# Graph network kernel on one core: passes 4 and 5 form ten tiles of a span by products instead of nine, and SyncE fetches one tile a span row by row in passes 2, 4 and 5

## Chip, cores and metric

One core of a Trainium2 chip runs the whole kernel. The metric is the device time of one execution in microseconds (us). Before the change three runs took 10041.58, 10043.68 and 10048.95 us; the median, 10043.68 us, is the time that counts.

## What is computed

A graph of 6250 nodes with 64 features and 206250 edges (`src`, `dst`, sorted by `dst`) goes through four layers. Cut to what matters here:

```python
# layer 0 (attention), layer 2 (attention with edge features): passes 1 and 3
agg = segment_sum(alpha[:, :, None] * v[src], dst, num_segments=N)
# layer 1 (gated messages): pass 2
msgs = x_t[src] * mlp2(edge_attr_32) * dp_scale
aggregated = segment_sum(msgs, dst, num_segments=N)
# layer 3 (GIN, twice the same sum over edges): passes 4 and 5
agg = segment_sum(x[src], dst, num_segments=N)
```

Each layer walks over all edges, fetches a row of a node table for the `src` of every edge, and adds the rows up by `dst`. The last layer does it twice (with `x`, and with the second matrix's product), so there are five passes. The change is about how the rows `x[src]` of some edges are obtained in passes 2, 4 and 5.

## The kernel before, in words

**Tiles, groups, spans.** Edges are cut into tiles of 128 (one edge per partition), 1612 tiles; 8 tiles are a group (202 groups); 8 groups are a span (64 tiles, `SPAN = 8`), 25 spans and two groups at the end (`SPANS`, loop_spans L663). Nodes are cut into 49 blocks of 128 (`BLOCKS`), seven blocks per step (`STEP = 7`), so that seven steps of a span cover all blocks.

**Gathered tiles.** GpSimd (POOL) issues one indirect DMA per tile; it takes 128 rows of the table by the tile's `src` numbers. Pass 2 does so in gather_gated (L672 to L682), passes 4 and 5 in gather_gin (L691 to L705), passes 1 and 3 in gather (L715). In pass 2 the last 5 tiles of a span's group 7 are left out (`SOME = 5`), in passes 4 and 5 nine tiles (`WIDE = 9`): all of group 7, and the first tile of the next span's group 0. The rows land in `gin_rows`, four buffers of a group each; POOL may start group g when group g - 4 has been used (`message` in pass 2, `reduced` in passes 4 and 5; group 7's buffer is not used in passes 4 and 5, so that group 3 waits for group g - 8).

**Multiplied tiles.** The tiles left out are formed on TensorE (PE): a 128 x 128 matrix says which edge takes which node of a block, and it is multiplied by the block of the table in three bf16 parts (192 columns). Over 49 blocks this adds up to the rows of the edges. The steps are:

- SyncE (SP) loads the line of the edges' node codes, spread over all partitions (`line_all`, L610; in pass 2 `line_b`, L532).
- ScalarE (ACT) turns it into `block_of` (L623; pass 2 L890).
- For each block VectorE (DVE) compares `block_of` with the block's number (L1732; pass 2 L1617), and ACT does two of seven in passes 4 and 5 with two activations (L634 and L639). The results go into a ring of 14 slots (`RING`, slot at L571).
- PE multiplies each slot's nine tiles (L1388) and adds up in PSUM.
- At the end of a span ACT and DVE join the three parts (high L642, join L1735) into `dense`.

**Order in a span of passes 4 and 5.** PE: for r = 0 to 6, seven blocks (L1388), then the sums of gathered group r (gathered_group L1370, products on L1068); then the group of multiplied tiles. DVE: for each group the one-hot matrix (L1469) and the eight additions of the group before (L1487), then the comparisons for the step ahead; at r = 6 it does the first seven blocks of the next span, and then join (L1744 to L1753), so that join stands behind the wait for the next span's block numbers. ACT: its share of the comparisons, block_numbers of the next span, its share of that span's first step, high (L649 to L656).

**SyncE's queue.** It is in order. In passes 4 and 5 it held only the line of each span (dense_lines L604 to L613), asked for as soon as the line before it had been read. In pass 2 it loads the edge features of each group (load_edges L477 to L489), two groups ahead at most, and the line in the middle of a span (gated_dma L526 to L545). In passes 1 and 3 it reads eight node numbers into registers and issues eight loads of 128 rows with an address from a register (load_windows L518 to L521).

Of the kernel before, what the change touches and what calls it, by code (L numbers as in the profile page):

```python
# [24 lines left out]
P = 128  # L25
GROUP = 8
# [3 lines left out]
SPAN = 8  # L30
RING = 14
WIDE = 9
# [3 lines left out]
CHAIN2 = 4  # L36


def build_gnn(nc, x, src, dst, edge_attr_32, edge_attr_64,
# [70 lines left out]
    with ctx:  # L110
# [74 lines left out]
        def gathers(name):  # L185
# [12 lines left out]
        starts_in = sem("starts_in")  # L198
# [5 lines left out]
        parts_in = sem("parts_in")  # L204
# [3 lines left out]
        parts_back = sem("parts_back")  # L208
# [10 lines left out]
        normed = sem("normed")  # L219
        stored = sem("stored")  # L220

        K0 = sems("kv0", "xt_ps xt proj_ps proj table table_odd")
        O0 = sems("out0", "staged whole acc_ps den mixed mixed_ps mixed_t proj_ps added")
# [3 lines left out]
        O2 = sems("out2", "staged acc_ps den mixed")  # L227
# [15 lines left out]
        row_gathered = [sem(f"row_gathered{s}") for s in range(4)]  # L243
        dense_sems = sems("dense", "ids parts line block chosen distance picked mm high joined rows")
# [76 lines left out]
        assert at_ring + (RING - 2) * ED // 2 <= BIGW - NPAD  # L321
        edge_words = edge_t[:].rearrange("p u k f -> p (u k f)")
        zeros = edge_words[0:1].bitcast(bf16)[:, 0:6 * D]
        distance = edge_words[:, 3 * D:3 * D + ED // 2].bitcast(bf16).rearrange("p (k e) -> p k e", e=P)
        lane = window[:].rearrange("p u k f -> p (u k f)")[:, 0:1]
        number = window[:].rearrange("p u k f -> p (u k f)")[:, 1:1 + BLOCKS]
        dense = product[:].rearrange("p u k f -> p (u k) f")[:, 0:WIDE + 1, :]
        line_all = onehot_t[:].rearrange("p u k e -> p (u k) e")[:, 0:WIDE, :]
        block_of = message[:].rearrange("p u k f -> p (u k f)")[:, 0:WIDE * (P + 2) // 2].bitcast(bf16).rearrange(
            "p (k e) -> p k e", e=P + 2)[:, :, 0:P]  # L330
        dense_ps = psum[:, 2:7, 0:6 * D].rearrange("p b (q f) -> p b q f", f=3 * D)
        assert WIDE == 2 * 5 - 1
# [117 lines left out]
        LINES_OUT = 16 * 5  # L450
        STORED = 16 * CHUNKS
# [74 lines left out]
        def gated_dma(sp):  # L526
# [9 lines left out]
            def span(j, s):  # L536

                for r in range(SPAN):
                    load_edges(sp, B0, edge_attr_32, SPAN * j + r, r % 2)
                    if r == SPAN // 2 and not (isinstance(j, int) and j == SPANS - 1):  # L540
                        line(j + 1)
            line(0)
# [28 lines left out]
        def slot(t, s):  # L571

            n = (BLOCKS * s + t) % RING
            return chosen[:, n, :] if n < RING - 2 else chosen_last[n - RING + 2]
# [29 lines left out]
        def dense_lines(sp, G):  # L604
# [8 lines left out]
            loop_spans(sp, line)  # L613

        def dense_act(act, G):
# [11 lines left out]
            def pick(j, r, s):  # L627

                for t in range(STEP * r, STEP * (r + 1)):
                    if t % STEP in BY_ACT:  # L630
# [8 lines left out]
                        nc.scalar.activation(slot(t, s).rearrange("p (k e) -> p k e", e=P), distance, ACT.Relu,  # L639
# [19 lines left out]
            act.wait_ge(dense_sems["parts"], parts_of_pass(G))  # L659
# [12 lines left out]
        def gather_gated(pool):  # L672

            for g in range(GROUPS):
                if g >= SPAN // 2:
                    pool.wait_ge(B0["message"], g - SPAN // 2 + 1)
                for k in range(GROUP):
                    t = g * GROUP + k
                    if t < TILES and not (g < SPANS * SPAN and g % SPAN == SPAN - 1 and k >= GROUP - SOME):
# [4 lines left out]
        gated_each = [2 * GROUP, 2 * GROUP, 2 * GROUP, 2 * GROUP - SOME]  # L684
        gated_all = [SPANS * n + m for n, m in zip(gated_each, (GROUP, GROUP - (GROUPS * GROUP - TILES), 0, 0))]
# [5 lines left out]
        def gather_gin(pool, G, table):  # L691

            for g in range(GROUPS):
# [13 lines left out]
        def gin_landed(G, j, r):  # L707

            own = [(2 * GROUP - 1) * SPANS + GROUP, 2 * GROUP * SPANS + GROUP - (GROUPS * GROUP - TILES),
                   2 * GROUP * SPANS, GROUP * SPANS]  # L710
            before = gated_all[r % 4] + (0 if G is G0 else own[r % 4])
            each = [2 * GROUP - 1, 2 * GROUP, 2 * GROUP, GROUP][r % 4]
# [156 lines left out]
        def gated_act(act):  # L869
# [30 lines left out]
            def span(j, s):  # L900

                for r in range(SPAN):
# [5 lines left out]
                    hidden(SPAN * j + r + 1, (r + 1) % 2)  # L908
            features(0, 0)
# [451 lines left out]
        def gin_pe(pe, G):  # L1361
# [8 lines left out]
            def gathered_group(j, r, landed_now):  # L1370

                first_dense = r == 0 and not (isinstance(j, int) and j == 0)
                pe.wait_ge(row_gathered[r % 4], landed_now)
                group(SPAN * j + r, r % 2, lambda k: dense[:, GROUP, :] if first_dense and k == 0 else gin_rows[:, r % 4, k, :])

            def blocks(j, r, s):

                for t in range(STEP * r, STEP * (r + 1)):
# [4 lines left out]
                    if t == 0:  # L1383
                        for b in range((WIDE + 1) // 2):
                            nc.tensor.matmul(dense_ps[:, b].rearrange("p q f -> p (q f)"), zeros[:, 0:P], zeros,
                                             start=True, stop=False)
                    for q in range(WIDE):
                        mm = nc.tensor.matmul(dense_ps[:, q // 2, q % 2, :], slot(t, s)[:, q * P:(q + 1) * P],  # L1388
                                              parts_of[:, t, :], start=False, stop=t == BLOCKS - 1 and (q % 2 == 1 or q == WIDE - 1))
                    mm.then_inc(dense_sems["mm"], 1)  # L1390

            def span(j, s):

                for r in range(SPAN - 1):
                    blocks(j, r, s)
                    gathered_group(j, r, gin_landed(G, j, r))
# [5 lines left out]
            gathered_group(SPANS, 1, gin_landed(G, SPANS, 1) - 16 * (GROUPS * GROUP - TILES))  # L1402
# [53 lines left out]
        def quotients(dve, O, sums, i, to, eps):  # L1456
# [3 lines left out]
            nc.vector.tensor_scalar_add(chunk_d, sums[:, :, D:A], eps).then_inc(O["den"], 1)  # L1460
            dve.wait_ge(O["den"], 2 * i + 1)
            nc.vector.reciprocal(chunk_d, chunk_d).then_inc(O["den"], 1)
            dve.wait_ge(O["den"], 2 * i + 2)
# [33 lines left out]
        def mix_dve(dve, regs):  # L1497
# [66 lines left out]
            dve.wait_ge(parts_in, 16)  # L1564
# [32 lines left out]
        def gated_dve(dve, regs):  # L1597
# [51 lines left out]
            def span(j, s):  # L1649

                for r in range(SPAN):
# [531 lines left out]
```

## Time and profile before

| what | value |
|---|---|
| median of three runs | 10043.68 us |
| profiled execution, its own time | 10030.15 us |
| its span, first to last instruction | 10028.3 us |
| granted TensorE clock, mean | 0.867 |
| busy: PE / DVE / ACT / POOL | 77% / 69% / 31% / 72% |
| pass 2, first to last gather's start | 2377.1 to 4237.6 us |
| pass 4, first to last gather's start | 6456.7 to 8192.3 us |
| pass 5, first to last gather's start | 8233.8 to 9975.2 us |

A busy share alone doesn't say which engine sets the time. The chain of work that ended last does: it is followed back from the last instruction, at each step to what released it. "Issue" is time in which an engine waited for nothing that the profile shows. In the timelines the first number is the start, the second the length, both in us; in a list of groups, "mean" is that of one instruction in ns. SyncE's own instructions are marked SPq; a DMA_DIRECT2D there is the time it takes SyncE to issue a DMA, not that of the transfer.

### The profile page before, as it was taken

What the parts mean: (1) busy time and instruction counts of PE and PEld (TensorE: products, weight loads), DVE (VectorE), ACT (ScalarE), POOL (GpSimd) and SP (SyncE); (2) the same over time, 40 slices, a digit from 0 to 9 for tenths busy, and PEclk for the clock granted to TensorE, in tenths of its full rate; (3) what the DMA queues carried; (4) which work ended last, traced back from release to release, by engine and by line L of the source; (5) the groups of instructions that cost most, each with busy time, mean ns of one, the idle gap of its engine ahead of it and who ended that gap; (6) DMA issues with size and microseconds to landing.
All of it is one profiled execution on the core that took longest, in us unless ns stands there. A gap on an engine that the chain in (4) does not pass through costs nothing.

```text
span 10028.3 us, 208528 instructions
## 1 busy us (share of the span) xinstructions
PE 7740.5 (77%) x62918; PEld 6951.9 (69%) x62918; DVE 6910.1 (69%) x17234; ACT 3073.6 (31%) x3970; POOL 7185.3 (72%) x7644
## 2 busy tenths in 40 slices
PE   6777777757888888767777777688888878888887
PEld 5676676645666666666666666577777767777776
DVE  5777777756777777766666666777777767767767
ACT  2222222212111111131111111355555545555554
POOL 5777777754777777657777777577777767777775
PEclk7777777768999999978888888899999989999998
DMA  5333333312222222234444444211111111111111
GB/s 117 80 80 79 80 80 80 79 46 40 47 47 46 48 46 46 40 93 104 104 103 104 104 104 103 65 37 37 35 37 37 35 36 37 35 38 38 35 38 31
DMA packets 1227576, 619.22 MB, mean 62 GB/s; under 512 B 1067729, under 2 KB 1096355, under 8 KB 1226676
## 3 DMA queue, kind: packets, MB, share of 16 engines
q0 software_dynamic: 241248, 352.27, 16.2%
q1 hardware_dynamic: 985556, 257.15, 11.6%
q8 instruction: 424, 6.95, 0.3%
q14 instruction: 348, 2.85, 0.1%
HBM read 587.74 MB, written 24.85 MB: 61 GB/s over the span
## 4 chain that ended last, share of the span: by engine, by line
POOL 63%; issue 24%; PE 5%; DVE 4%; DMA 3%; ACT 1%; DVEq 0%; SPq 0%; ACTq 0%; POOLq 0%
POOL work L728 26%; POOL work L703 23%; POOL work L680 14%; PE psum L1068 1%; DMA work<-kv_table,src_idx 1%; PE psum L1388 1%; DVE big L1433 0%; ACT big L806 0%; PE psum L1089 0%; PE psum L1019 0%; PE psum L996 0%; DMA work<-x_table,src_idx 0%; DVE big L1487 0%; PE psum L1042 0%; DVE psum L1513 0%
## 5 line engine op out<-in xcount | busy, mean ns | idle before, releaser
L728 POOL DMA_INDIRECT work<-kv_table,src_idx x3224 | 3042.1, 944 | 1120.1 <-issue 1019.2
L1487 DVE TENSOR_TENSOR acc<-acc,psum 64x128 f32 (+1 forms) x4040 | 1135.7, 281 | 1065.1 <-PE psum L1068 833.5
L680 POOL DMA_INDIRECT work<-xt_table,src_idx x1487 | 1408.5, 947 | 491.2 <-issue 452.3
L1388 PE MATMUL psum<-big 128*128 128x192 bf16 x18918 | 1680.1, 251 | 1.1 <-issue 0.9
L1388 PEld LDWEIGHTS psum<-big 128*128 128x128 bf16 x18918 | 1594.0, 100 | 86.9 <-issue 80.0
L703 POOL DMA_INDIRECT work<-y_table,src_idx x1387 | 1319.9, 952 | 429.4 <-issue 420.3
L703 POOL DMA_INDIRECT work<-x_table,src_idx x1387 | 1314.1, 947 | 432.9 <-issue 419.0
L1068 PE MATMUL psum<-onehot,work 128*64 128x128 f32 x6464 | 924.2, 304 | 544.1 <-DMA work<-x_table,src_idx 191.4
L1469 DVE TENSOR_TENSOR onehot<-psum,dst_rel 128x1024 f32<-128x1024 f32 x1010 | 1224.2, 1212 | 116.9 <-issue 66.2
L1068 PEld LDWEIGHTS psum<-onehot,work 128*64 128x64 f32 x6464 | 815.7, 154 | 626.3 <-issue 419.5
L1487 DVE TENSOR_TENSOR big<-big,psum 64x128 f32 (+1 forms) x4040 | 1136.5, 281 | 28.4 <-DVE acc L1487 25.1
L1042 PEld LDWEIGHTS psum<-work,onehot_t 128*128 128x128 f32 x6464 | 969.1, 237 | 216.8 <-issue 214.4
L1042 PE MATMUL psum<-work,onehot_t 128*128 128x64 f32 x6464 | 996.9, 321 | 157.4 <-ACT onehot_t L925 141.8
L1732 DVE TENSOR_SCALAR big<-message 128x1152 bf16<-128x1152 bf16 x1576 | 1067.5, 737 | 0.2 <-DVE big L1769 0.2
L1048 PE MATMUL psum<-ident,onehot 128*128 128x128 f32 x3232 | 582.7, 339 | 478.5 <-DVE onehot L1469 460.6
L639 ACT ACTIVATE big<-edge_t,work 128x1152 bf16<-128x1152 bf16 x526 | 660.3, 1255 | 903.2 <-PE psum L1388 873.5
L1068 PE MATMUL psum<-onehot,message 128*64 128x128 f32 (+1 forms) x6464 | 832.4, 285 | 134.8 <-DVE big L1487 134.4
L1068 PEld LDWEIGHTS psum<-onehot,message 128*64 128x64 f32 (+1 forms) x6464 | 761.3, 146 | 220.2 <-DVE big L1487 176.0
L634 ACT ACTIVATE edge_t<-message,work 128x1152 bf16<-128x1152 bf16 x700 | 878.9, 1256 | 48.0 <-DVE big L1769 23.4
L1048 PEld LDWEIGHTS psum<-ident,onehot 128*128 128x128 f32 x3232 | 458.4, 173 | 589.5 <-DVE onehot L1469 522.1
L1089 PE MATMUL psum<-big,message 128*68 128x130 f32 x3232 | 607.7, 366 | 146.5 <-DVE big L1487 138.8
L1089 PEld LDWEIGHTS psum<-big,message 128*68 128x68 f32 x3232 | 551.6, 197 | 162.2 <-issue 156.9
(254 smaller groups left out, 9699.7 us busy)
## 6 DMA issues: line engine op xcount, KB each, us to landing
work<-q_table SPq DMA_DIRECT2D x3232, 32.0 KB
work<-kv_table,src_idx POOLq DMA_INDIRECT x3224
edge_in<-in_edge_attr_dram SPq DMA_DIRECT2D x201, 256.0 KB
onehot_t<-code_line SPq DMA_DIRECT2D x50, 576.0 KB
edge_in<-in_edge_attr_dram SPq DMA_DIRECT2D x201, 128.0 KB
work<-xt_table,src_idx POOLq DMA_INDIRECT x1487
work<-x_table,src_idx POOLq DMA_INDIRECT x1387
work<-y_table,src_idx POOLq DMA_INDIRECT x1387
```

Of the source, the lines that this page charges most:

```text
L634: nc.scalar.activation(distance, block_of, ACT.Abs, bias=number[:, t:t + 1], scale=-1.0).then_inc(dense_sems["distance"], 1)
L680: pool.indirect_dma_start(gin_rows[:, g % 4, k, :], None, xt_table, bass.IndirectOffsetOnAxis(src_idx[:, t:t + 1], 0)).then_inc(row_gather ...
L703: pool.indirect_dma_start(gin_rows[:, r % 4, k, :], None, table, bass.IndirectOffsetOnAxis(src_idx[:, t:t + 1], 0)).then_inc(row_gathered[ ...
L728: pool.indirect_dma_start(gathered_rows(u, width)[:, k, :], None, table, bass.IndirectOffsetOnAxis(src_idx[:, t:t + 1], 0)).then_inc(C["ga ...
L1042: last = nc.tensor.matmul(to[:, k * D:(k + 1) * D], onehot_t[:, u, k, :], window[:, u, k, :], start=True, stop=True)
L1048: last = nc.tensor.transpose(to[:, k // 4, k % 4 * P:(k % 4 + 1) * P], onehot[:, u, k, :], ident[:])
L1068: last = nc.tensor.matmul(to[0:width, k // 4, k % 4 * P:(k % 4 + 1) * P], of(k), onehot[:, u, k, :], start=True, stop=True)
L1089: last = nc.tensor.matmul(tile_sums(k)[0:A, :], message[:, u, k, :], coded[:, u, k, :], start=True, stop=True)
L1388: mm = nc.tensor.matmul(dense_ps[:, q // 2, q % 2, :], slot(t, s)[:, q * P:(q + 1) * P], parts_of[:, t, :], start=False, stop=t == BLOCKS ...
L1469: nc.vector.tensor_tensor(onehot[:, u, :, :], columns.unsqueeze(1).to_broadcast([P, GROUP, P]), dst_rel[:, bass.ds(g * GROUP, GROUP)].unsq ...
L1487: nc.vector.tensor_tensor(to, to, of(k)[0:width, 0:P], ALU.add).then_inc(C["added"], 1)
L1732: nc.vector.tensor_scalar(slot(t, s), block_of, float(t), None, ALU.is_equal).then_inc(dense_sems["chosen"], 1)
```

## The change

It does four things.

1. `WIDE` goes from 9 to 10: in passes 4 and 5 the first two tiles of the next span's group 0 are formed by products too. A slot is 1280 columns wide instead of 1152. The line is read as five pieces of 256 instead of nine of 128. Four slots of the ring move into the first part of `big`, where the table of pass 4 or 5 is written out from; DVE and ACT therefore wait for `stored` (the table's stores) before they write the first slot.
2. In spans 1 to 24 of passes 2, 4 and 5 the gather of tile 2 of group 1 is left out. SyncE loads the tile's 128 node numbers into one partition (`row_index`), reads them into 16 registers at a time, and issues one DMA per row of 64 numbers, 128 of them, into one of two buffers (`single_rows`). In pass 2 there are 16 rows after each group's edge load, and ACT copies the tile into its place in `gin_rows`; in passes 4 and 5 PE reads the buffer itself.
3. In passes 4 and 5 the line of span j + 1 is asked for behind the 128 rows of span j + 1 in SyncE's queue.
4. Several semaphores are merged into one (`lines_in`, `den`), and the counts that the waits compare with are adapted.

```diff
-WIDE = 9
+WIDE = 10
+LINES = 5
+BY_ROW = 1
+ROW_TILE = 2
...
-        chosen = big[:, at_ring:at_ring + (RING - 2) * ED // 2].bitcast(bf16).rearrange("p (n e) -> p n e", e=ED)
-        chosen_last = [edge_in[:].rearrange("p u k f -> p (u k f)")[:, 0:ED // 2].bitcast(bf16),
-                       window[:].rearrange("p u k f -> p (u k f)")[:, P:P + ED // 2].bitcast(bf16)]
+        chosen = big[:, at_ring:at_ring + (RING - 4) * ED // 2].bitcast(bf16).rearrange("p (n e) -> p n e", e=ED)
+        chosen_last = big[:, 0:4 * ED // 2].bitcast(bf16).rearrange("p (n e) -> p n e", e=ED)
...
+        def is_by_row(g, k):
+            return SPAN <= g < SPANS * SPAN and g % SPAN == BY_ROW and k == ROW_TILE
...
+        def row_numbers(sp, j, s):
+            sp.dma_start(row_index[:, s, :], src[bass.ds(((j * SPAN + BY_ROW) * GROUP + ROW_TILE) * P, P)]
+                         .rearrange("(a e) -> a e", a=1)).then_inc(lines_in, 16)
...
+        def fetch_rows(sp, landed_now, table, regs, s, part):
+            sp.load(regs, row_index[:, s, part * len(regs):(part + 1) * len(regs)])
+            for n in range(len(regs)):
+                at = part * len(regs) + n
+                row = sp.snap(regs[n], min_val=0, max_val=N - 1)
+                sp.dma_start(single_rows[at:at + 1, s, :], table[bass.ds(row, 1), :]).then_inc(landed_now[s], 16)
...
             def span(j, s):
+                last = isinstance(j, int) and j == SPANS - 1
+                first = isinstance(j, int) and j == 0
                 for r in range(SPAN):
                     load_edges(sp, B0, edge_attr_32, SPAN * j + r, r % 2)
-                    if r == SPAN // 2 and not (isinstance(j, int) and j == SPANS - 1):
+                    if r == SPAN // 2 and not last:
                         line(j + 1)
+                    if r == 0 and not last:
+                        if not (isinstance(j, int) and j < 2):
+                            sp.wait_ge(rows_put, j - 1)
+                        sp.wait_ge(lines_in, numbers_in(B0, j + 1))
+                        row_numbers(sp, j + 2, s)
...
+                    if not last:
+                        fetch_rows(sp, gated_rows_in, xt_table, regs, 1 - s, r)
...
+        def gin_dma(sp, G, table, regs):
...
+            def span(j, s):
+                if isinstance(j, int) and j == SPANS - 1:
+                    return
+                if not (isinstance(j, int) and j < 2):
+                    sp.wait_ge(G["reduced"], SPAN * (j - 1) + BY_ROW + 1)
+                sp.wait_ge(lines_in, numbers_in(G, j + 1))
+                row_numbers(sp, j + 2, s)
+                if isinstance(j, int) and j == 0:
+                    sp.wait_ge(stored, STORED if G is G0 else 2 * STORED)
+                for part in range(P // len(regs)):
+                    fetch_rows(sp, gin_rows_in, table, regs, 1 - s, part)
+                line(j + 1, 1 - s)
...
-            act.wait_ge(dense_sems["parts"], parts_of_pass(G))
+            act.wait_ge(dense_sems["chosen"], chosen_before(G) + 1)
+            act.wait_ge(stored, STORED if G is G0 else 2 * STORED)
             pick(0, 0, 0)
...
-                    if t < TILES and not (g > 0 and r == 0 and k == 0):
+                    if t < TILES and not is_by_row(g, k) and not (g > 0 and r == 0 and k < WIDE - GROUP):
...
+                    if r == BY_ROW - 1 and not (isinstance(j, int) and j == 0):
+                        act.wait_ge(gated_rows_in[s], rows_fetched(B0, j, s))
+                        act.wait_ge(B0["message"], SPAN * j + BY_ROW - SPAN // 2 + 1)
+                        nc.scalar.copy(gin_rows[:, BY_ROW, ROW_TILE, :], single_rows[:, s, :]).then_inc(rows_put, 1)
...
+                if by_row:
+                    pe.wait_ge(gin_rows_in[s], rows_fetched(G, j, s))
...
+                    if r == BY_ROW and not (isinstance(j, int) and j == 0):
+                        dve.wait_ge(rows_put, j)
...
             dve.wait_ge(dense_sems["parts"], parts_of_pass(G))
+            dve.wait_ge(stored, STORED if G is G0 else 2 * STORED)
             choose(0, 0, 0)
```

## Rows read from the trace of the kernel before

**Rows 1.** The page: the chain that ended last, by engine and by line.
```profile
POOL 63%; issue 24%; PE 5%; DVE 4%; DMA 3%; ACT 1%; DVEq 0%; SPq 0%; ACTq 0%; POOLq 0%
```
**Rows 2.** Gathers by line: count, ns min/median/max, first and last start.
```profile
L680 POOL DMA_INDIRECT work<-xt_table,src_idx x1487: 940/944/4116, 2377.1 to 4237.6; - x186
L703 POOL DMA_INDIRECT work<-x_table,src_idx x1387: 940/944/4117, 6456.7 to 8192.3; - x199
L703 POOL DMA_INDIRECT work<-y_table,src_idx x1387: 940/944/4192, 8233.8 to 9975.2; - x199
```
**Rows 3.** Waits in 7000 to 7700 us: total us, times, longest.
```profile
POOL work L703 <- issue: 169.7, 557, 0.3
PE psum L1068 <- DMA work<-x_table,src_idx: 73.9, 36, 2.9
POOL work L703 <- PE psum L1068: 1.2, 4, 0.3
```
**Rows 4.** Timeline of PE around the turn of a span in pass 4.
```profile
7014.07 3.55 PE L1068 MATMUL psum<-onehot,work 128*64 128x128 f32 x16 [2.81 <-DMA work<-x_table,src_idx]
7020.84 3.58 PE L1068 MATMUL psum<-onehot,work 128*64 128x128 f32 x16 [3.22 <-DVE big L1487]
7025.86 5.37 PE L1388 MATMUL psum<-big 128*128 128x192 bf16 x63
7031.16 1.96 PE L1068 MATMUL psum<-onehot,work 128*64 128x128 f32 x16
7033.06 3.89 PE L1388 MATMUL psum<-big 128*128 128x192 bf16 x45
7062.84 1.96 PE L1068 MATMUL psum<-onehot,work 128*64 128x128 f32 x16 [2.72 <-DMA work<-x_table,src_idx]
```
**Rows 5.** Busy us in stretches of 70 us: length, PE, PEld, DVE, ACT, POOL, clock, DMA share.
```profile
7000.00:7070.00 70.00, 59.38 (x607) 55.76 (x605) 51.18 (x114) 36.99 (x30) 52.84 (x56) 0.95 0.18 37
sum 490.00, PE 412.34 PEld 383.94 DVE 349.26 ACT 264.00 POOL 370.37; mean PE 58.91 PEld 54.85 DVE 49.89 ACT 37.71 POOL 52.91
```
**Rows 6.** Lines that make the slots: DVE in passes 4, 5 and in pass 2; ACT.
```profile
L1732 DVE TENSOR_SCALAR big<-message x1576: 730/735/756, 6472.1 to 9951.2; 128x1152 bf16<-128x1152 bf16 x197
L1617 DVE TENSOR_SCALAR big<-work x1225: 464/469/490, 2393.3 to 4207.9; 128x640 bf16<-128x640 bf16 x175
L634 ACT ACTIVATE edge_t<-message,work x700: 1254/1255/1259, 6472.0 to 9939.6; 128x1152 bf16<-128x1152 bf16 x175
```
**Rows 7.** SyncE's window loads with register addresses: a burst of eight, and the lines' instructions.
```profile
201.37 4.01 SPq L521 DMA_DIRECT2D work<-q_table  x8
L520 SPq FUSED_REGOPS  x3232: 44/44/60, 104.0 to 6377.8; - x191
L521 SPq DMA_DIRECT2D work<-q_table x3232: 332/333/3094, 104.2 to 6377.9; - x191
L518 SPq TENSOR_LOAD <-starts x404: 521/525/733, 103.3 to 6373.3; - x135
```
**Rows 8.** SyncE's DMAs of one row: the end of `src`, two lines of 128 numbers.
```profile
12.19 0.23 SPq L1777 DMA_DIRECT2D acc<-in_src_dram  x1
L1787 SPq DMA_DIRECT2D part_line<-onehot_t x1: 250/250/250, 39.3 to 39.3; - x1
29.87 9.40 SPq L1786 DMA_DIRECT2D part_line<-onehot_t  x1
```
**Rows 9.** SyncE's other work in pass 2 and its line in passes 4 and 5.
```profile
L484 SPq DMA_DIRECT2D edge_in<-in_edge_attr_dram x402: 367/383/582, 2375.9 to 6362.0; - x134
L484 SPq FUSED_REGOPS  x372: 52/55/66, 2507.0 to 6350.1; - x186
L610 SPq DMA_DIRECT2D onehot_t<-code_line x50: 332/338/506, 6454.9 to 9816.6; - x50
```
**Rows 10.** What SyncE waited for over the span: total us, times, longest.
```profile
SPq L610 <- ACT message L623: 3131.0, 48, 69.9
SPq L484 <- PE psum L1248: 1696.6, 199, 12.8
```

More of the change, by code:

```diff
@@ L243, in build_gnn @@
         row_gathered = [sem(f"row_gathered{s}") for s in range(4)]
+        gated_rows_in = [sem(f"gated_rows_in{s}") for s in range(2)]
+        gin_rows_in = [sem(f"gin_rows_in{s}") for s in range(2)]
+        rows_put = sem("rows_put")
         dense_sems = sems("dense", "ids parts line block chosen distance picked mm high joined rows")
@@ L612, in line @@
                                  "(a e) -> a e", a=1).to_broadcast([P, ED])).then_inc(dense_sems["line"], 16)
-            loop_spans(sp, line)
+            def span(j, s):
[10 more added lines that the diff above has]
+                line(j + 1, 1 - s)
+            sp.wait_ge(lines_in, numbers_in(G, 0))
+            row_numbers(sp, 1, 1)
+            line(0, 0)
+            loop_spans(sp, span)
         def dense_act(act, G):
@@ L638, in pick @@
                             act.wait_ge(dense_sems["mm"], BLOCKS * (turn_of(G) + j) + t - RING + 1)
-                        nc.scalar.activation(slot(t, s).rearrange("p (k e) -> p k e", e=P), distance, ACT.Relu,
+                        nc.scalar.activation(slot(t, s).rearrange("p (k e) -> p k e", k=LINES), distance, ACT.Relu,
                                              bias=number[:, 1:2], scale=-1.0).then_inc(dense_sems["picked"], 1)
@@ L678, in gather_gated @@
                     t = g * GROUP + k
-                    if t < TILES and not (g < SPANS * SPAN and g % SPAN == SPAN - 1 and k >= GROUP - SOME):
+                    if t < TILES and not is_by_row(g, k) and not (
+                            g < SPANS * SPAN and g % SPAN == SPAN - 1 and k >= GROUP - SOME):
                         pool.indirect_dma_start(gin_rows[:, g % 4, k, :], None, xt_table,
@@ L707, in gin_landed @@
         def gin_landed(G, j, r):
[L709 removed]
+            own = [(3 * GROUP - WIDE) * SPANS + GROUP, (2 * GROUP - 1) * SPANS + 1 + GROUP - (GROUPS * GROUP - TILES),
                    2 * GROUP * SPANS, GROUP * SPANS]
             before = gated_all[r % 4] + (0 if G is G0 else own[r % 4])
[L712 removed]
+            each = [3 * GROUP - WIDE, 2 * GROUP - 1, 2 * GROUP, GROUP][r % 4]
             return 16 * (before + each * j + GROUP * (r // 4 + 1))
@@ L1368, in group, with gathered_group, rows_at @@
                 reduce(G, u, bank[0], D, rows)
-            def gathered_group(j, r, landed_now):
-                first_dense = r == 0 and not (isinstance(j, int) and j == 0)
+            def gathered_group(j, r, landed_now, s=None):
+                later = not (isinstance(j, int) and j == 0)
+                by_row = later and r == BY_ROW and s is not None
+                def rows_at(k):
+                    if later and r == 0 and k < WIDE - GROUP:
+                        return dense[:, GROUP + k, :]
+                    if by_row and k == ROW_TILE:
+                        return single_rows[:, s, :]
+                    return gin_rows[:, r % 4, k, :]
                 pe.wait_ge(row_gathered[r % 4], landed_now)
-                group(SPAN * j + r, r % 2, lambda k: dense[:, GROUP, :] if first_dense and k == 0 else gin_rows[:, r % 4, k, :])
+                if by_row:
+                    pe.wait_ge(gin_rows_in[s], rows_fetched(G, j, s))
+                group(SPAN * j + r, r % 2, rows_at)
             def blocks(j, r, s):
@@ L1383, in blocks @@
                     if t == 0:
-                        for b in range((WIDE + 1) // 2):
+                        for b in range(WIDE // 2):
                             nc.tensor.matmul(dense_ps[:, b].rearrange("p q f -> p (q f)"), zeros[:, 0:P], zeros,
@@ L1459, in quotients @@
                 dve.wait_ge(O["mixed_ps"] if O is O0 else O["mixed"], i)
[L1460 to L1463, printed above, removed]
+            turn = 2 * i if O is O0 else 2 * (CHUNKS + i)
+            nc.vector.tensor_scalar_add(chunk_d, sums[:, :, D:A], eps).then_inc(den, 1)
+            dve.wait_ge(den, turn + 1)
+            nc.vector.reciprocal(chunk_d, chunk_d).then_inc(den, 1)
+            dve.wait_ge(den, turn + 2)
             nc.vector.tensor_tensor(heads(to), heads(sums[:, :, 0:D]), chunk_d.unsqueeze(3).to_broadcast([P, CHUNK, H, DH]),
```

78 lines of the change are left out of this document (47 added, 31 removed).

## Prediction

> **What bounds the kernel now.** I read the chain of waits first: 63% of it is POOL's work and most of the 24% called issue are the pauses between POOL's instructions [rows 1]. The gathers by line then give POOL's pace: pass 4 starts 1387 gathers in 6456.7 to 8192.3 us, (8192.3 - 6456.7) / 1386 = 1.252 us each; pass 5 gives 1.256, pass 2 (4237.6 - 2377.1) / 1486 = 1.252 [rows 2]. In 700 us of pass 4 POOL waited for another engine for only 1.2 us, while PE waited 73.9 us for gathered rows [rows 3]. So in passes 2, 4 and 5 POOL issues without a break and a gather removed is worth 1.25 us, until another engine is slower. POOL's time per span is 55 x 1.25 = 68.7 us in passes 4 and 5, and 59 x 1.25 = 73.7 us in pass 2. PE is the engine that could take over: it is busy 58.9 of 70 us [rows 5]. SyncE is nearly idle: in passes 4 and 5 it waited 3131 us for 48 lines [rows 10].
>
> **Gathers removed.** The second tile of group 0 goes in groups 8, 16 to 200, 25 of them per pass 4 or 5; the tile fetched by row goes in spans 1 to 24, 24 of them in each of three passes: 2 x 25 + 3 x 24 = 122 gathers, 122 x 1.25 = 152 us. The last of each of passes 4 and 5 (group 200) does not count: there the end is set by PE's chain behind group 198. That leaves 120 x 1.25 = **150 us** (60 in each of passes 4 and 5, 30 in pass 2). POOL's new pace is 66.2 us a span in passes 4 and 5, and 72.4 in pass 2.
>
> **PE, passes 4 and 5.** 63 products take 7031.16 - 7025.86 = 5.30 us, 84 ns each; a group's sums 7033.06 - 7031.16 = 1.90 us [rows 4]. The change adds 49 products a span, 4.1 us. Two bounds for PE's new time per span. As a chain without any wait for rows: 7 x (5.30 + 0.59 + 1.90) = 54.5 us, plus the turn of a span from the end of group 6 (7017.62) to the next blocks (7025.86), 8.2 us: 62.8 us [rows 4]. From the shares: 58.9 busy + 4.1 + what it idles for reasons other than gathers, (70 - 58.9) - 7.4 = 3.7 us: 66.7 us [rows 3, 5]. POOL's 66.2 lies near the upper bound. I take the chain's, since in the stretch shown PE catches up with POOL within the span (it waits for rows again at 7062.84), but book 2.5 us per pass for spans where it does not, 5 in all.
>
> **DVE and ACT.** A comparison of 640 columns takes 0.469 us, one of 1152 0.735 [rows 6]: 0.52 ns a column, so 1280 take 0.80, and 35 a span add 2.3 us to 49.9 busy of 70 [rows 5]. ACT's 28 wide activations add at most 28 x 1.255 x 128/1152 = 3.9 us to 37.7. Both stay below 66: nothing, hidden behind POOL; without that cover they would lie in PE's chain only at the turn, some 1.5 us a span. The wait for `stored` ahead of the first slot costs nothing, because POOL waits for the same stores and then needs 10 us for group 0. The merged semaphores move no work. ACT's copy of a tile in pass 2 is 64 columns wide, once a span: hidden.
>
> **SyncE, the price that decides.** Each row costs a register operation, a move and a DMA. The window loads of passes 1 and 3 have this very form, and a burst of eight takes 4.01 us, (4.01 - 0.33) / 7 = 0.526 us each, 0.333 of it the DMA itself and 0.193 the rest [rows 7]. These move 128 rows each. A DMA of one row took 0.23 and 0.25 us [rows 8], with a fixed address. The row fetches are of one row with an address from a register: between 0.193 + 0.232 = 0.425 and 0.526 us. I take p = 0.193 + 0.25 = **0.443 us**, since the shape is that of the single rows. Reading eight registers takes 0.52 us, 0.55 with its pause [rows 7]; sixteen take between 0.55 (one instruction, no dearer) and 1.1 us (twice that); I take 0.83. Per span of passes 4 and 5: 128 x 0.443 + 8 x 0.83 + about 1.3 for the line, the numbers and waits (0.34 and its registers each [rows 9]) = **64.6 us**. Per span of pass 2 also eight edge loads at 0.38 + 0.06 + 0.13 = 0.57 [rows 9]: 64.6 + 4.6 = **69.2 us**. Both are under POOL's 66.2 and 72.4, with 1.6 and 3.2 us to spare. That is thin: with both prices at their upper ends they are 77.4 and 82.0.
>
> What is queued behind SyncE's rows: in pass 2 the edge loads. They are asked for two groups ahead, and SyncE now waits 8.5 us of each 9.2 us step for leave to load [rows 10]; a delay by 16 rows (8 us) fits in two steps. In passes 4 and 5 it is the line. Before, it was asked for a whole span early; now SyncE asks for line 1 about 65 us after the pass began, and ACT wants it when the comparisons of span 0 are done, near 48 gathers or 60 us. With its landing (estimated at 4 us) the line is about 9 us late. Behind ACT's block numbers stand DVE's next comparisons and join, and behind these PE's next blocks. The cover is POOL's lead of four groups: group 8's sums ended at 7033.1; in the new order POOL needs them 6 + 7 + 8 + 8 gathers after 7012, at 7048, 15 us later [rows 4]. So the late line costs nothing as long as SyncE is not slower than POOL by more than (15 - 9) / 24 = 0.3 us a span: the threshold is about 66.5 us in passes 4 and 5, and some 72.4 in pass 2. Without this cover each us of SyncE over it costs 24 us a pass.
>
> A rule of the Trainium skill speaks against my price: "DMA: Bandwidth & Descriptors", section on why a DMA increments its semaphore by 16, says that a DMA from SyncE that runs on fewer than 16 engines has its sequencer write the rest of the increments itself. By that rule a one-row transfer has more to do at issue than a wide one and would not be cheaper than 0.526; the sum would be rival A's. Rows 8 are shorter than rows 7 all the same, so I keep 0.443.
>
> **Sum.** -150 + 5 = -145 us against the profiled execution's 10030.15, that is 9885. The median of the runs stands 13.5 us above that execution; so I forecast 10043.7 - 145 = **9899 us**.
>
> **Rivals.**
> A. SyncE becomes the bound, *slower*. A row costs the window loads' 0.526 us. SyncE's span is 128 x 0.526 + 6.6 + 1.3 = 75.2 us in passes 4 and 5 and 79.8 in pass 2. Each pass 4 or 5: (75.2 - 66.5) x 24 - 60 = +149; pass 2: (79.8 - 72.4) x 24 - 30 = +148; together +446, 10490 us; with register reads at 0.55 (8 x 0.28 x 24 x 3 = 161 less) still +285, 10330. It decides from about p = 0.477, where the gain is zero; beyond that each 0.01 us costs 9216 rows x 0.01 = 92 us. For: the same instructions, address from a register, and up to 16 registers a load. Against: rows 8.
> B. SyncE just above POOL, a part of the gain: p = 0.46 to 0.475 or dear register reads. At p = 0.47: 68.1 and 72.7 us, 2 x (38 - 60) + (7 - 30) = -67, 9977 us.
> C. PE becomes the bound in passes 4 and 5. At its upper bound 66.7 the loss is 2 x 12 us, 9911; at 68.7 both passes stand as before and only pass 2's 30 us are left, 10014. For: rows 5; the turn of a span runs with sums of 3.55 us instead of 1.96 [rows 4], at the lower clock. Against: the chain's 62.8.
> D. Rows of one partition queue up in the DMA hardware, and SyncE is held at the issue. For: once a single-row DMA behind a big one was held for 9.4 us [rows 8]. Against: bursts of eight keep an even pace [rows 7]. At 0.6 us a row: 128 x (0.6 - 0.526) x 24 x 3 = 680 us more than A, 11170.
> That the gathers are not removed can be excluded by the code.
>
> **Chances.** Forecast as it stands 0.58 (own range 9880 to 9935), B 0.13, C 0.07, A 0.15, D 0.04, within 0.2% for other reasons 0.03. 0.2% (20 us) is about what a measurement of this kernel can tell from no change. Faster: 0.58 + 0.12 + 0.07 = 0.77; same 0.04; slower 0.19. Leaving out A and D, the range goes from 9880 to 10080.
>
> **What would show it.** Right: SyncE's single-row DMAs near 0.25 us and 0.44 us apart; 1338 gathers in each of passes 4 and 5, still 1.25 us apart; passes 60 us shorter, pass 2 30 us; POOL's waits near nothing; the comparison at 0.80 us. Wrong by A or B: ACT's block numbers wait for the line in every span, PE waits for block numbers or slots, POOL for PE's sums, and SyncE no longer waits for anything. Wrong by C: POOL waits for PE's sums while the line is early. The prediction fails outright if a row costs 0.48 us or more.

## The result and the profile after

The changed kernel takes 9980.18 us (median; 9973.91 to 9981.89) against 10043.78 us of the kernel before in the same comparison: a ratio of 0.9939, 95% interval 0.9928 to 0.9951. It is faster, by 64 us or 0.6%; forecast were 145 us, and 9980 lies inside the range of 9880 to 10080. So the sign was right and less than half of the gain came (the interval of the ratio excludes 1).

The chain that ended last (the page, by engine and by line) now has an engine in it that was absent in [rows 1]:

```profile
POOL 40%; issue 25%; SPq 24%; PE 5%; DVE 3%; DMA 2%; ACT 1%; DVEq 0%; ACTq 0%; POOLq 0%
POOL work L797 26%; SPq L559 16%; POOL work L749 14%; SPq L555 5%; SPq L558 3%; DMA work<-kv_table,src_idx 1%; PE psum L1472 1%; PE psum L1141 1%; PE psum L1162 1%; PE psum L1115 0%; DVE big L1517 0%; PE psum L1069 0%; ACT big L875 0%; PE psum L1092 0%; PE psum L1121 0%
```

24% of the span is SyncE's own work: L559 is the DMA of one row, L555 the read into registers, L558 the register operation per row. POOL's share fell from 63% to 40%, and its gathers of passes 4 and 5 (L772) are not in the chain at all: in these two passes the chain runs along SyncE's queue.

The gathers by line (count, ns min/median/max, first and last start), to be read beside [rows 2]:

```profile
L749 POOL DMA_INDIRECT work<-xt_table,src_idx x1463: 940/944/4111, 2377.1 to 4208.2; - x183
...
L772 POOL DMA_INDIRECT work<-x_table,src_idx x1338: 938/944/4100, 6429.4 to 8152.1; - x192
L772 POOL DMA_INDIRECT work<-y_table,src_idx x1338: 938/944/4182, 8207.6 to 9913.2; - x192
```

The counts are those forecast, and a gather still takes 0.944 us. The pace tells the passes apart. In pass 2 it is (4208.2 - 2377.1) / 1462 = 1.252 us as before, and the pass's gathers end 29.4 us sooner. In pass 4 it is 1722.7 / 1337 = 1.288, in pass 5 1705.6 / 1337 = 1.276: POOL is held up. From the first gather to the first of the next pass, or to the end of the span:

| | pass 4 | pass 5 |
|---|---|---|
| before | 1777.1 | 1794.5 |
| full change | 1778.2 | 1772.1 |
| difference | +1.1 | -22.4 |
| forecast | -57.5 | -57.5 |

Pass 2 gave its 30 us, pass 5 gave 22 of 57 and pass 4 nothing. The sum, -29 + 1 - 22 = -50, is close to the difference of the two spans (10028.3 - 9979.7 = 48.6); pass 3 gave 2 us back. The medians differ by 64: the profiled execution before was a quick one (10030.15 us), the one after the slowest of its four (9981.89).

Who waited for whom over the whole span (total us, times, longest), first two engines, then SyncE's queue, to be read beside [rows 3, 10]:

```profile
ACT message L690 <- DMA onehot_t<-code_line: 504.3, 44, 16.9
POOL work L772 <- PE psum L1141: 96.9, 78, 6.1
```
```profile
SPq L491 <- PE psum L1321: 62.7, 8, 10.0
```

ACT's block numbers (L690) wait for the line in 44 of 50 spans, up to 16.9 us. SyncE's long wait for lines, 3131 us before, is gone. Its wait in pass 2 fell from 1697 us to 63 us.

SyncE's issues at the turns of two spans that follow each other in pass 4 (start, length, both us). The single DMA on L660 is the line, L546 loads the next node numbers:

```profile
6830.96 0.36 SPq L660 DMA_DIRECT2D onehot_t<-code_line  x1
6838.02 0.25 SPq L546 DMA_DIRECT2D work<-in_src_dram  x1
```
```profile
6903.19 0.36 SPq L660 DMA_DIRECT2D onehot_t<-code_line  x1
6904.08 0.23 SPq L546 DMA_DIRECT2D work<-in_src_dram  x1
```

In one turn the next issue starts 0.9 us after the line's, in the other 7.1 us after it. SyncE's code is a loop over two spans. The chain of waits in that stretch (start, length, what) shows where these 6.2 us are:

```profile
6831.51 4.19 issue
6835.69 0.07 SPq L735
...
6835.82 0.06 SPq L670
6835.88 1.88 issue
6837.76 0.09 SPq L546
```

L735 is the loop's head: after the jump back SyncE stands still for 4.19 us, and 1.88 us more three instructions later, without waiting for anything that the profile shows. In the mean of pass 4 the lines are 66.3 us apart where there is no jump and 72.2 where there is one (6831.0, 6903.2, then 6969.5), so a jump costs 6.0 us there; in pass 5 they are 66.15 and 70.6 us apart, 4.5 us a jump. Each pass has ten such jumps. In the loop the mean cycle is 69.2 us in pass 4 and 68.4 in pass 5, over POOL's 66.2 in both; over all 24 distances of a pass, four of them ahead of the first jump, it is 68.7 and 68.0.

The Trainium skill has this rule, in "Runtime: NRT & Kernel Launch", section "Instruction fetch mechanics": instructions are fetched ahead in sequence only, and a taken branch whose target is not in the current window of pages stalls the engine until the page has been fetched. The trace agrees, with 4.2 and 1.9 us. It also shows the fetch: the packed trace lists the DMA packets of kind instruction one by one, and the page has their totals (packets, MB, share), here of queue 14 after; before it were 348 packets:

```profile
q14 instruction: 635, 5.19, 0.2%
```

In the stop at 6831.51 a packet of 8 KB on this queue starts at 6834.15 and takes 0.31 us, and SyncE goes on at 6835.69; in the second stop one starts at 6836.29 and takes 0.44 us, and SyncE goes on at 6837.76. It is the same in every stop behind a jump of passes 4 and 5, ten first ones (3.8 to 4.5 us) and ten second ones (1.8 to 2.3) in pass 4, ten (3.9 to 4.6) in pass 5: exactly one such packet inside, and SyncE goes on 1.0 to 1.3 us after its end.

The kernel before had a jump in the same loops, and there it was cheap. Its loop held 10 recorded instructions in passes 4 and 5 and 60 in pass 2, and the pause behind the jump was 0.12 and 0.24 us. Now the bodies are 804 and 853 recorded instructions long, and the stop is about 4.1 us and 2.6 us. The prediction had no term for it.

The prices of SyncE's work (count, ns min/median/max), to be read beside [rows 7, 8]:

```profile
L559 SPq DMA_DIRECT2D work<-x_table x3072: 224/225/289, 6430.9 to 8077.1; - x192
L555 SPq TENSOR_LOAD <-work x576: 1132/1227/1421, 2377.6 to 9830.5; - x192
```

A row's DMA takes 0.225 us, under the 0.23 and 0.25 of [rows 8], and none in pass 4 more than 0.289; a read of 16 registers takes 1.23 us, over my upper bound of 1.1.

### The profile page after: what moved, and what is told of

Same layout as the page of the kernel before. It is cut to its first block, busy times and chain, and to the rows that moved or that the text cites. A ratio compares the mean times of both kernels' runs of the same rounds, so it can differ in the third digit from the quotient of the medians.

```text
span 9979.7 us, 242022 instructions
## 1 busy us (share of the span) xinstructions
PE 7889.5 (79%) x65368; PEld 7117.5 (71%) x65368; DVE 7024.2 (70%) x17234; ACT 3226.8 (32%) x3994; POOL 7070.2 (71%) x7522
## 4 chain that ended last, share of the span: by engine, by line
POOL 40%; issue 25%; SPq 24%; PE 5%; DVE 3%; DMA 2%; ACT 1%; DVEq 0%; ACTq 0%; POOLq 0%
POOL work L797 26%; SPq L559 16%; POOL work L749 14%; SPq L555 5%; SPq L558 3%; DMA work<-kv_table,src_idx 1%; PE psum L1472 1%; PE psum L1141 1%; PE psum L1162 1%; PE psum L1115 0%; DVE big L1517 0%; PE psum L1069 0%; ACT big L875 0%; PE psum L1092 0%; PE psum L1121 0%
## 5 line engine op out<-in xcount | busy, mean ns | idle before, releaser
L1472 PE MATMUL psum<-big 128*128 128x192 bf16 x24500 | 2130.2, 249 | 0.0
L1472 PEld LDWEIGHTS psum<-big 128*128 128x128 bf16 x24500 | 2045.9, 99 | 81.7 <-issue 76.1
L749 POOL DMA_INDIRECT work<-xt_table,src_idx x1463 | 1386.0, 947 | 484.5 <-issue 445.8
L772 POOL DMA_INDIRECT work<-x_table,src_idx x1338 | 1267.8, 948 | 466.4 <-issue 395.0
L772 POOL DMA_INDIRECT work<-y_table,src_idx x1338 | 1273.6, 952 | 439.8 <-issue 396.7
L1819 DVE TENSOR_SCALAR big<-message 128x1280 bf16<-128x1280 bf16 x1750 | 1299.1, 803 | 91.3 <-ACT message L690 81.4
L706 ACT ACTIVATE big<-edge_t,work 128x1280 bf16<-128x1280 bf16 x700 | 953.4, 1362 | 784.1 <-PE psum L1472 737.2
L1141 PE MATMUL psum<-onehot,work 128*64 128x128 f32 x6464 | 882.1, 295 | 390.4 <-DVE big L1572 357.4
L1141 PEld LDWEIGHTS psum<-onehot,work 128*64 128x64 f32 x6464 | 777.6, 148 | 460.2 <-DVE big L1572 337.3
L701 ACT ACTIVATE edge_t<-message,work 128x1280 bf16<-128x1280 bf16 x700 | 953.4, 1362 | 56.5 <-DVE big L1819 31.7
```

What stands on the lines that cost most here:

```text
L772: pool.indirect_dma_start(gin_rows[:, r % 4, k, :], None, table, bass.IndirectOffsetOnAxis(src_idx[:, t:t + 1], 0)).then_inc(row_gathered[ ...
L1141: last = nc.tensor.matmul(to[0:width, k // 4, k % 4 * P:(k % 4 + 1) * P], of(k), onehot[:, u, k, :], start=True, stop=True)
L1819: nc.vector.tensor_scalar(slot(t, s), block_of, float(t), None, ALU.is_equal).then_inc(dense_sems["chosen"], 1)
```

## Experiments

Three theories stood at the start. **S**: SyncE is the bound of passes 4 and 5, by its throughput (about 66 us of work a span, and the jump). **L**: only the line's place behind the rows costs. **P**: PE, with 49 more products a span, is the bound. A rule of thumb from the prediction's numbers goes with S: a pass of 4 or 5 changes by (cycle - 66.5) x 24 - 60 us against before, and by -60 at best. With the loop's 69.2 and 68.4 this gives +5 and -14, with the 68.7 and 68.0 of the whole pass -7 and -24; measured were +1 and -22.

### e1: no jump

```diff
+        def all_spans(eng, span):
+            for j in range(SPANS):
+                span(j, j % 2)
...
             line(0, 0)
-            loop_spans(sp, span)
+            all_spans(sp, span)
```

> SyncE's work for passes 4 and 5 is written out in full instead of as a loop over pairs of spans; nothing else changes. Theory S (SyncE is the bound; its cycle is 66.1 us of work a span plus 6.1 us in pass 4 and 4.4 us in pass 5 at each jump back, every second span): lines are asked for 66.1 us apart throughout, that is POOL's own 66.2, so pass 4 gets some 60 us and pass 5 some 40 us shorter: 9880 us. Theory P (PE, with 490 products a span and its slow turn, is the bound, SyncE only looks like it): no change, 9980 us.

Measured: 9897.42 us, ratio 0.9862 (0.9845 to 0.9878). The gathers run at (8111.4 - 6434.8) / 1337 = 1.254 us again:

```profile
L777 POOL DMA_INDIRECT work<-x_table,src_idx x1338: 940/945/4116, 6434.8 to 8111.4; - x192
L777 POOL DMA_INDIRECT work<-y_table,src_idx x1338: 940/945/4185, 8157.4 to 9839.8; - x192
```

ACT's waits for the line, which had been 504 us, are nearly gone, and POOL and not SyncE is in the chain (waits; the page):

```profile
ACT message L690 <- DMA onehot_t<-code_line: 48.8, 6, 11.7
```
```profile
POOL 62%; issue 23%; PE 7%; DVE 3%; DMA 2%; ACT 1%; SPq 0%; DVEq 0%; ACTq 0%; POOLq 0%
```

Passes 4 and 5 took 1722.6 and 1737.7 us: 54.5 and 56.8 less than before the change, where 57.5 had been forecast for each. Of the 100 us that theory S foretold against the full change 83 came; P falls, since PE did all of the new work, and POOL waited for PE's sums for 2 us in both passes together.

One more thing changed with the jump. Written out, a span needs six instructions fewer for addresses (395 recorded instead of 401), and the lines are 65.5 us apart instead of 66.3. Since 66.3 lies under the threshold too, the jump is what counts by the sum; e9, further on, takes away jumps and little else.

### e2: the line first

```diff
             def span(j, s):
...
+                line(j + 1, 1 - s)
                 if not (isinstance(j, int) and j < 2):
                     sp.wait_ge(G["reduced"], SPAN * (j - 1) + BY_ROW + 1)
...
                     fetch_rows(sp, gin_rows_in, table, regs, 1 - s, part)
-                line(j + 1, 1 - s)
```

> In passes 4 and 5 the line of the next span is asked for ahead of the 128 rows instead of behind them. The rows of a span are needed only at group 1, after blocks 0 to 13 and group 0's sums, some 20 to 25 us after the line. Theory S: SyncE's cycle stays 69.2 and 68.4 us a span, so both passes are still paced by it, but each ends once 20 to 25 us earlier: 9935 us. Theory L (only the lateness of the line costs, not SyncE's throughput): both passes go at POOL's pace, 9885 us. Theory P: 9980 us.

Measured: 9908.42 us, ratio 0.9872 (0.9856 to 0.9888). That is midway between S (9935) and L (9885). The loop with its jump is still there. In pass 4 SyncE's cycle is still 68.7 us in the loop (lines 66.4 and about 71 us apart), in pass 5 it is 67.5 (66.1 and 68.9): in this order a jump costs less. Yet the gathers nearly keep POOL's pace, 1684.3 us in pass 4 against 1676.6 in e1:

```profile
L772 POOL DMA_INDIRECT work<-x_table,src_idx x1338: 940/945/4110, 6443.8 to 8128.1; - x192
```

ACT no longer waits for a line, but for 3.5 us in all of pass 4. I had put the rows' lead over the line too low. The rows of a span are wanted only by group 1's sums, whose place in the trace before is near 7038 [rows 4], while block numbers were started at 7003.55: 35 us later, not 20 to 25. With the 15 us of POOL's lead on top (the prediction's figure, so an estimate) that covers some 50 us of lag, and SyncE collects about as much in pass 4: 23 distances of 68.4 us in the mean against POOL's 66.2 make 50 us. What is left over shows in pass 4: PE waits for the single rows there, and not in pass 5 (total us, times, longest).

```profile
PE psum L1141 <- DMA work<-x_table: 24.7, 4, 7.4
```

From the last gather to pass 5's first it takes 54.7 us, in e1 46.0. The chain of waits still runs along SyncE in most of pass 4, and SyncE's share of the whole chain is 10%. So L is half right: the throughput is too low in both orders, but behind the rows the line starts 9 us late (the prediction's estimate), and ahead of them the lag fits in once. Where the cycle is a little longer it does not; e7 below shows that.

### e3 and e5: no rows, half of the rows

e3 takes the by-row tile out of passes 4 and 5 and leaves the ten multiplied tiles.

```diff
-                    if t < TILES and not is_by_row(g, k) and not (g > 0 and r == 0 and k < WIDE - GROUP):
+                    if t < TILES and not (g > 0 and r == 0 and k < WIDE - GROUP):
...
-                by_row = later and r == BY_ROW and s is not None
+                by_row = False
...
-                for part in range(P // len(regs)):
-                    fetch_rows(sp, gin_rows_in, table, regs, 1 - s, part)
                 line(j + 1, 1 - s)
```

> In passes 4 and 5 no tile is fetched by row (POOL gathers it, 54 gathers a span), and the line is asked for early; ten tiles are still formed by products, and pass 2 keeps its rows. Theory S: POOL is the bound at 54 x 1.25 = 67.4 us a span, passes 4 and 5 are each 25 x 1.25 = 31 us shorter than before the change, pass 2 30 us: 10044 - 92 = 9952 us. Theory P: PE with ten tiles is the bound, passes 4 and 5 stay as long as with the full change: 9980 us or more.

e5 fetches 64 rows instead of 128, so that its result leaves out what the other 64 edges of the tile would have added:

```diff
-                for part in range(P // len(regs)):
+                for part in range(P // len(regs) // 2):
```

> In passes 4 and 5 only 64 of the 128 rows of the tile are fetched (the other 64 rows of that tile are left out of the sums as they should be); POOL, PE, DVE and ACT do the same work as with the full change. Theory S: SyncE's cycle is about 37 us, POOL's 66.2 us a span is the bound, 9885 us, and the line waits for nothing. Theory P: no change, 9980 us.

Measured: e3 9945.85 us, ratio 0.9908 (0.9892 to 0.9925); e5 9883.47 us, ratio 0.9849 (0.9832 to 0.9865). Both as S says. In e3 passes 4 and 5 are 1753.3 and 1767.2 us long, 24 and 27 less than before, for 25 gathers each. Less SyncE work gives a faster kernel even though POOL has 24 more gathers a pass than with the full change: the by-row tile, as put in, took back all that the tenth product tile had given in pass 4 (-24 became +1) and some of it in pass 5 (-27 became -22). In e5 every other engine does the full work and the pass runs at POOL's pace, (8100.7 - 6426.2) / 1337 = 1.252 us. PE is then busy 643.1 of 700 us between 6900 and 7600 us, against 590.8 before: close to full, and still not the bound. POOL waited for PE's sums for 1.2 us in each of the two passes.

### e9 and e10: fewer jumps, and the full change again

e9 walks SyncE's passes 4 and 5 over four spans an iteration:

```diff
+            span(0, 0)
+            span(1, 1)
+            with eng.Fori(1, 6) as i:
+                for m in range(4):
+                    span(4 * i + (m - 2), m % 2)
+            for j in range(22, SPANS):
+                span(j, j % 2)
```

> SyncE's loop in passes 4 and 5 goes over four spans an iteration instead of two: 5 jumps back a pass instead of 11, the same rows, reads and lines. If each jump holds SyncE up by the 6.3 us (pass 4) and 4.4 us (pass 5) seen with the full change, the passes get 6 x 6.3 = 38 and 6 x 4.4 = 26 us shorter: 9980 - 64 = 9916 us, between the full change and the version with no jump (9897). If what a jump costs grows with the size of the loop's body, or it was something else that recurs every second span, there is no gain or less than half of it.

> The full change once more, unaltered, beside the four-span loop on one chip: 9980 us, 0.6% under the kernel before.

Measured on one chip: e9 9923.31 us, ratio 0.9877 (0.9861 to 0.9894); e10 9988.47 us, ratio 0.9940 (0.9923 to 0.9956). The difference is 65 us where 64 were foretold from the jump's price. The trace shows four jumps a pass where the full change has ten: six fewer, as reckoned. Lines are 66.0 to 66.3 us apart three times and about 72 us the fourth time, so the stop goes with the jump and not with every second span. In pass 4 a jump costs 6.2 us with a loop body of twice the size (1605 recorded instructions), hardly more than before. In pass 5 it costs 5.9 us instead of 4.5: the second stop, absent there with two spans, is back, again with one instruction packet in each. What decides between one stop and two wasn't tested, and the 64 and 65 us agree more closely than the single prices do.

### e4, e7, e8: how many registers a read

In passes 4 and 5 the reads are cut smaller: 8 registers a read in e4 with the loop and in e7 without it and with the line first, 4 registers a read in e8 without the loop. e4's edit:

```diff
-                for part in range(P // len(regs)):
-                    fetch_rows(sp, gin_rows_in, table, regs, 1 - s, part)
+                for part in range(P // GROUP):
+                    fetch_rows(sp, gin_rows_in, table, regs[0:GROUP], 1 - s, part)
```

> In passes 4 and 5 SyncE reads 8 node numbers at a time into registers instead of 16; the loop and the order of the full change stay. If 8 registers cost what they cost in passes 1 and 3 (0.52 us and 0.03 pause) against 1.23 + 0.03 for 16, a span's 128 rows take 16 x 0.55 = 8.8 instead of 8 x 1.26 = 10.1 us: SyncE's cycle falls by 1.3 us to 67.9 and 67.1 us. Theory S: about 24 x 1.3 = 30 us less in each of passes 4 and 5, 9925 us. Rival (the price of a read hangs on where the numbers lie, not on how many): 8 cost as much as 16, the cycle grows by 10 us, slower than before the change.

> As the one before, with 8 registers a read in passes 4 and 5: SyncE about 64 us a span, nothing left for it to hold up: 9884 us, the same as with 16.

> Price of a register read by size: 4 registers at a time, 32 reads a span, no jump back. If a read is proportional to its registers (0.52 us for 8), 4 take about 0.26 us and the 32 reads of a span 9.3 us, SyncE's cycle stays at 65 us and the time at 9897 us; if most of it is fixed (0.45 us), 32 x 0.48 = 15.4 us instead of 10.1, a cycle of 70.8 us, and passes 4 and 5 are (70.8 - 66.5) x 24 = 103 us longer each than at POOL's pace: 10100 us.

All three expectations were wrong in the time. Only e4's rival and e8's second branch had it getting slower: e4's by far more than measured (a cycle 10 us longer, where it was 2), e8's by less (10100 us). Measured: e4 10115.40 us, ratio 1.0077 (1.0060 to 1.0094); e7 9945.67, ratio 0.9901 (0.9885 to 0.9918); e8 10301.77, a single run. The reads (count, ns min/median/max; pass 2's 192 reads of 16 are the upper end of each row), of e4 and of e8:

```profile
L555 SPq TENSOR_LOAD <-work x960: 691/782/1403, 2375.5 to 9957.6; - x192
```
```profile
L555 SPq TENSOR_LOAD <-work x1728: 459/557/1416, 2372.8 to 10157.2; - x192
```

With 4, 8 and 16 registers a read takes 0.557, 0.782 and 1.227 us: 0.33 us and 0.056 us per register, on one straight line through three sizes. Cutting the reads therefore adds a fixed price each time, and 8 from this place cost 0.26 us more than the 8 of [rows 7], from which I had worked out the gain. The window loads read from another tensor and behind a wait, these directly behind a DMA; which of the two makes the difference stays open. The rule of thumb holds for e4 and e8 too. e4's lines are 69.2 and 73.5 us apart, so its cycle is 69.2 + 4.3 / 2 = 71.4: (71.4 - 66.5) x 24 - 60 = +57 us, and pass 4 took 8256.8 - 6425.0 = 1831.8, +55. e8's is 75.1: +146, measured 8356.7 - 6425.0 = 1931.7, +155.

e7 has the line first, as e2, and a cycle of 68.7 us in both passes without any jump. Its passes took 1749.5 and 1762.3 us, only 28 and 32 less than before the change. ACT hardly waits for a line there, but PE waits for the single rows, ten times in pass 4 and seven times in pass 5 (31.9 and 29.0 us). So with a cycle 2.5 us over POOL's the rows' lateness decides in this order too, and it needs no jump for that.

### e6: both orders at once, no jump

e1's and e2's edits together.

> No jump back in SyncE's passes 4 and 5, and the line asked for ahead of the rows. Theory S: SyncE needs 65.5 us a span and has two spans of lead, POOL is the bound from first to last: 9884 us, as with half of the rows. If the first lines' lateness (about 9 us in the first spans) costs nothing, it equals the version that only has no jump, 9897 us.

Measured: 9898.05 us, ratio 0.9858 (0.9842 to 0.9875); e1 had 0.9862. The two are equal within their intervals. Once SyncE's cycle is under POOL's, the place of the line in the queue is worth nothing that these runs can tell, and the first lines' lateness is covered as the prediction had it.

## Why the prediction was half right

**Bound before, gathers removed.** Right: a gather is worth 1.25 us, 122 were removed, and with SyncE out of the way passes 4 and 5 give 54.5 and 56.8 us (e1) for the forecast 57.5, pass 2 29.4 for 30. The forecast of 9899 us is e1's and e6's time within 2 us (ratios 0.9862 and 0.9858; forecast 0.9856), and not that of the change.

**SyncE's price, the step that failed.** The text had 64.6 us a span for passes 4 and 5: rows 56.7, reads 6.6, "about 1.3 for the line, the numbers and waits". Measured, without the jump, were 128 x 0.428 = 54.8 for the rows (the median from row to row is 0.416 us, 0.225 of it the DMA, but about one step in forty takes 0.7 us or more), 8 x 1.25 = 10.0 for the reads, and 1.5 for the rest, 66.3 in all. The row was 1.9 us a span too dear in my sum, and the reads were 3.4 too cheap, outside my bounds. These two errors half cancelled, by luck. What was left, 1.7 us, had used up the margin of 1.6 us to POOL's 66.2, yet not the 66.5 of the threshold. The term that was missing is the jump back of SyncE's loop: 6.0 us every second span in pass 4, 4.5 in pass 5, so 3.0 and 2.2 a span. With it the cycle stood at 69.2 and 68.4 us and over the threshold, and e1 and e9 show that the gain comes back as the jumps go. The jump alone on top of my 64.6 would have made 67.6 and 66.8, over the threshold as well, though by much less. The loop was there to be read in the listing; its jump had no row in my sum, and in the kernel before, with its short body, it had cost 0.12 us.

**The threshold.** It held: with 66.5 us a span, and 24 us a pass for each us above it, the pass times of the full change, e4, e8 and e9 come out within some 11 us (e9's mean cycle of 67.1 gives -46 for each pass, measured were -36 and -46). The estimate of 4 us for the line's landing was good: a line asked for at 7041.86 let ACT start at 7046.15.

**The direction of A.** From the rule of the Trainium skill ("DMA: Bandwidth & Descriptors", section on why a DMA increments its semaphore by 16) that the sequencer itself writes the rest of the increments when a DMA runs on fewer than 16 engines, the prediction had drawn that a one-row transfer would not be cheaper at issue. No row here shows who writes them; the price went the other way, 0.225 us against 0.333 for 128 rows. Rival B, "SyncE just above POOL", is what happened, and the signs named for A or B are the ones that appeared: ACT waited for the line in 44 of 50 spans, POOL for PE's sums, SyncE for nothing. Of B's two conditions the dear register reads came true and a p of 0.46 to 0.475 did not; the larger part was the jump, which B didn't have. That its example of 9977 us lies 3 us from the measured 9980 is luck. The sign I had named for a right forecast, single-row DMAs near 0.25 us and 0.44 us apart, came true and the forecast failed all the same: a price of one term doesn't vouch for the sum.

**PE.** The chain's bound of 62.8 us was the better one: POOL waited for PE's sums for 1 or 2 us at most in a pass of e1 or e5, and 63 products had become 70 at 84 ns (5.88 us between starts). (Rival C's sum for the upper bound is off: 24 us in place of the 5 already booked make 9918, not 9911.) PE's turn of a span got slow in the full change only because it waited for the line: 12.73 us before the group of multiplied tiles, 3.22 before the change [rows 4] (timeline of PE):

```profile
7058.56 3.52 PE L1141 MATMUL psum<-onehot,work 128*64 128x128 f32 x16 [12.73 <-DVE big L1572]
```

The row names DVE's additions, but DVE itself stood behind ACT's block numbers (started at 7046.15) and these behind the line (asked for at 7041.86). In e1, where the line is in time, the same wait is 3.23 us again:

```profile
6981.14 3.44 PE L1146 MATMUL psum<-onehot,work 128*64 128x128 f32 x16 [3.23 <-DVE big L1577]
```

A wait is put down to the engine next to it, and the cause was two engines further.

**Pass 2.** The time was right, the margin was not. I gave SyncE 69.2 us against POOL's 72.4. The requests for node numbers are 70.9 and 73.8 us apart in turn, 72.4 in the mean, which is POOL's own figure, and the 63 us of waiting that are left stand in eight waits that all come behind 4106 us, in the last span, where SyncE fetches no rows. While it fetches rows it never waits for leave to load: the 3 us of margin were not present, and the time came out right with nothing to spare. **DVE and ACT** as forecast: a comparison takes 0.802 us (0.80), a wide activation 1.362 (at most 1.39).

## What to carry to other kernels

When work is moved to a queue that had none, add up that queue's whole cycle before anything else: each read into registers, each address, and the jump back of its loop. A jump that cost next to nothing in a loop of ten instructions can cost microseconds once the loop holds hundreds. A margin of 2% over the bound is no margin if one term has no row. An engine's loop is best checked by the distance between two issues of the same line: an alternation of 66 and 72 us points at the loop at a glance, and writing the loop out, or doubling its body, is the test. If a request has to share a queue with a long burst, put the one that is wanted first ahead of it.

## What the runs showed of the hardware that was not expected

- A jump back in SyncE's loop cost 0.12 us where the body had 10 recorded instructions and 0.24 with 60 (kernel before). With 804 (two spans, 256 rows) it cost 6.0 us in pass 4, in two stops, and 4.5 in pass 5, in one; with 1605 (four spans, e9) 6.2 and 5.9, in two stops each. With 853 instructions in pass 2 it was one stop of about 2.6 us, and with the line ahead of the rows (e2) 4.6 and 2.7 in passes 4 and 5. Each stop of the full change's passes 4 and 5 held one 8 KB packet of the instruction queue and ended 1.0 to 1.3 us after it. What decides between one stop and two wasn't tested.
- A read into registers took 0.33 us and 0.056 us for each register when it stood right behind a DMA (4, 8 and 16 registers).
- A DMA of one row of 256 bytes held SyncE for 0.225 us, one of 128 rows for 0.333. 128 single ones behind each other, 0.428 us apart in the mean, never stopped it: the longest of pass 4 took 0.289 us. So rival D's hold at the issue did not occur.
